# A four-layer graph network: the second aggregation's run totals go through linear rows, the decoder's stages are taken oldest first

## The diff under test

- Second aggregation: the totals of each pair are stored by SyncE to `t_run2` as linear rows; the carry between partitions is added there. GpSimd only gathers.
- Encoder: `late_pool` writes `t_run2` to `t_sum` during this stage, and the load of a block's sums waits for the groups it needs. GpSimd's addition of the own rows is gone: ScalarE writes `h`, scaled once more by `dis`, to `hb`, and TensorE adds it to the sums by a second product with the identity, in the place of the plain transpose.
- `late_pool` (both uses) splits a group's eight writes into two and six, with the wait for the group before between them.
- Decoder: on every engine the stages of the software pipeline run oldest block first, and a block's own rows are loaded before the wait for its groups.

```diff
@@ -207,6 +207,7 @@
         t_d = dram("t_d", (T, P, D))
+        t_run2 = dram("t_run2", (T * P + P, D))
         t_run3 = dram("t_run3", (T * P + P, H2))
...
@@ -375,7 +376,10 @@
         need = sb("need", [1, NB + 1], I32)
-        gs3 = dense[:, 9 * KD:9 * KD + SLOTS * GROUP * H2].rearrange("p (u c f) -> p u c f", u=SLOTS, c=GROUP)
+        gs3 = [dense[:, 9 * KD + i * GROUP * H2:9 * KD + (i + 1) * GROUP * H2].rearrange("p (c f) -> p c f", c=GROUP)
+               for i in range(SLOTS)]
+        gs2 = [t.rearrange("p k c f -> p (k c) f")[:, 0:GROUP, :] for t in (g, tot)] \
+            + [xT.rearrange("p w (a f) -> p (w a) f", f=D)]
         below = dense[0:1, 0:(NB + 1) * NGROUP].rearrange("p (b g) -> p b g", b=NB + 1)
...
@@ -422,15 +426,16 @@
         E2 = phase("edge", NPAIR, "ring joined bn mv var std rs sc nb h", GP)
-        R2 = phase("runs", NPAIR, "first second", SC)
+        R2 = phase("runs", NPAIR, "first second", SW)
         Z2 = phase("last_runs", 1, "made close total last:16")
-        L2 = phase("node", NB + 1, LN + "nb join h add dz scal tr trc mm relu mm2 y",
+        GL = {n: [m * len(range(u, NGROUP, SLOTS)) for u in range(SLOTS)] for n, m in (("load", 16), ("scat", 16 * GROUP))}
+        G2 = phase("late", NGROUP, "index written2", GL)
+        L2 = phase("node", NB + 1, LN + "nb join h sc2 dz scal tr trc mm relu mm2 y",
                    {"ld": slots(16), "lda": slots(16), "sto": slots(16), "stx": slots(16)})
...
         Z3 = phase("last_runs", 1, "made close total last:16")
-        G3 = phase("late", NGROUP, "index written",
-                   {n: [m * len(range(u, NGROUP, SLOTS)) for u in range(SLOTS)] for n, m in (("load", 16), ("scat", 16 * GROUP))})
+        G3 = phase("late", NGROUP, "index written3", GL)
         L3 = phase("node", NB + 1, "sc own scal tr trc d1 d1c d2 xb x3",
...
@@ -571,31 +576,37 @@
-        def late_pool(gp, s, runs, target, rows):
+        def late_pool(gp, s, written, runs, target, rows):
...
             def load(r, u):
...
                     gp.sem_inc(tick, 1)
-                gp.dma_start(rows[:, u, :, :].rearrange("p c f -> p (c f)"),
+                gp.dma_start(rows[u].rearrange("p c f -> p (c f)"),
                              runs[bass.ds((r * SLOTS + u) * GE, GE), :].rearrange("(p c) f -> p (c f)", c=GROUP)) \
...
-            def write(r, u):
+            def begin(r, u):
                 gp.wait_ge(s["index"].sem, s["index"].after(r * SLOTS + u + 1))
...
                 gp.sem_inc(tick, 1)
-                for c in range(GROUP):
+                write(u, 0, 2)
+
+            def go_on(r, u):
+                write(u, 2, GROUP)
+
+            def write(u, lo, hi):
+                for c in range(lo, hi):
                     gp.indirect_dma_start(target, bass.IndirectOffsetOnAxis(ap=gq[:, u, c:c + 1], axis=0),
-                                          rows[:, u, c, :], None, bounds_check=N - 1, oob_is_err=False) \
+                                          rows[u][:, c, :], None, bounds_check=N - 1, oob_is_err=False) \
                         .then_inc(s["scat"][u].sem, 16)
...
             def landed(r, u):
                 gp.wait_ge(s["scat"][u].sem, s["scat"][u].after((r + 1) * 16 * GROUP))
-                gp.sem_inc(s["written"].sem, 1)
-            group_loop(gp, (load, 0), (write, 1), (landed, 2))
+                gp.sem_inc(written.sem, 1)
+            group_loop(gp, (load, 0), (begin, 1), (landed, 2), (go_on, 1))
...
         def carry_pool(gp, s, z, runs, total):
...
@@ -892,14 +903,19 @@
             end_phase(sp, SP)
-            pair_loop(sp, (clear(t_yacc, zrow[:, :, 0:H2], E2["h"]), 0))
+
+            def keep_runs2(p):
+                sp.wait_ge(R2["second"].sem, R2["second"].after(p.q + 1))
+                sp.dma_start(t_run2[0:T * P, :].rearrange("(p t) f -> p t f", t=T)[:, bass.ds(p.q * 2, 2), :],
+                             tot[:, p.k, :, :]).then_inc(R2["keep"][p.k].sem, 16)
+            pair_loop(sp, (clear(t_yacc, zrow[:, :, 0:H2], E2["h"]), 0), (keep_runs2, 1))
             sp.wait_ge(CL["zeroed"].sem, CL["zeroed"].after(32 * NCLEAR))
...
             def enc_load(r, u, p):
...
                 if needed(b - SLOTS + 1):
-                    sp.wait_ge(L2["add"].sem, L2["add"].after(b - SLOTS + 1))
+                    sp.wait_ge(L2["h"].sem, L2["h"].after(b - SLOTS + 1))
                 if needed(r):
...
@@ -914,13 +930,17 @@
                     sp.wait_ge(L2["tr"].sem, L2["tr"].after(b - SLOTS + 1))
+                    sp.sem_inc(tock, 1)
+                groups = sp.value_load(need[0:1, bass.ds(b, 1)], min_val=1, max_val=NGROUP)
+                sp.wait_ge(G2["written2"].sem, G2["written2"].after(groups))
+                sp.sem_inc(tock, 1)
                 sp.dma_start(ain2[u][0:p], rows_of(t_sum, b, p)).then_inc(L2["lda"][u].sem, 16)
...
             def enc_store(r, u, p):
...
                 sp.dma_start(rows_of(t_y, b, p), yout[u][0:p]).then_inc(L2["sto"][u].sem, 16)
-            node_loop(sp, (enc_load, 0), (enc_sums, 1), (enc_store_x, 1), (enc_store, 6))
+            node_loop(sp, (enc_load, 0), (enc_store_x, 1), (enc_store, 6), (enc_sums, 1))
             stored(sp, L2, 16)
...
@@ -938,11 +958,11 @@
                     sp.sem_inc(tock, 1)
+                sp.dma_start(yown[u][0:p], rows_of(t_y, b, p)).then_inc(L3["lda"][u].sem, 16)
                 groups = sp.value_load(need[0:1, bass.ds(b, 1)], min_val=1, max_val=NGROUP)
-                sp.wait_ge(G3["written"].sem, G3["written"].after(groups))
+                sp.wait_ge(G3["written3"].sem, G3["written3"].after(groups))
                 sp.sem_inc(tock, 1)
                 sp.dma_start(yin[u][0:p], rows_of(t_yacc, b, p)).then_inc(L3["lda"][u].sem, 16)
-                sp.dma_start(yown[u][0:p], rows_of(t_y, b, p)).then_inc(L3["lda"][u].sem, 16)
...
             def dec_load(r, u, p):
...
@@ -954,7 +974,7 @@
                 sp.dma_start(rows_of(out, b, p), oa[u][0:p]).then_inc(L3["sto"][u].sem, 16)
-            node_loop(sp, (dec_sums, 0), (dec_load, 1), (dec_store, 4))
+            node_loop(sp, (dec_store, 4), (dec_load, 1), (dec_sums, 0))
             stored(sp, L3, 16)
...
@@ -1034,23 +1054,16 @@
             gath2 = rows_pool(gp, E2, t_xs[0:N, :], gx)
-            ends2, close2 = run_pool(gp, R2, R2["second"], t_sum, tot, Z2, msg[:, 0, 0, :])
-            pair_loop(gp, (gath2, 0), (ends2, 4))
-            close2()
+            pair_loop(gp, (gath2, 0))
+            carry_pool(gp, R2, Z2, t_run2, msg[:, 0, 0, :])
             end_phase(gp, PO)
-
-            def enc_add(r, u, p):
-                b = r * SLOTS + u
-                gp.wait_ge(L2["h"].sem, L2["h"].after(b + 1))
-                gp.wait_ge(L2["lda"][u].sem, L2["lda"][u].after(r * 16 + 16))
-                gp.tensor_tensor(ain2[u][0:p], ain2[u][0:p], h2[u][0:p], ALU.add).then_inc(L2["add"].sem, 1)
-            node_loop(gp, (enc_add, 0))
+            late_pool(gp, G2, G2["written2"], t_run2, t_sum, gs2)
             end_phase(gp, PO)
...
             end_phase(gp, PO)
-            late_pool(gp, G3, t_run3, t_yacc, gs3)
+            late_pool(gp, G3, G3["written3"], t_run3, t_yacc, gs3)
             end_phase(gp, PO)
...
             def edge_rows(p):
@@ -1431,7 +1444,7 @@
             def e2_sums(p):
                 v.wait_ge(E2["h"].sem, E2["h"].after(p.q + 1))
-                run_sums(v, R2, p, tot, g[:, p.k, 0, :], g[:, p.k, 1, :])
+                run_sums(v, R2, p, tot, g[:, p.k, 0, :], g[:, p.k, 1, :], 0, "keep")
             run_start(v, Z2, tot)
...
@@ -1453,12 +1466,14 @@
                 v.wait_ge(L2["sc"].sem, L2["sc"].after(b + 1))
+                nc.vector.tensor_tensor(sc[0:p, u, :], sc[0:p, u, :], dsl[0:p, u, :], ALU.mult).then_inc(L2["sc2"].sem, 1)
+                v.wait_ge(L2["sc2"].sem, L2["sc2"].after(b + 1))
                 nc.vector.scalar_tensor_tensor(out=nbi[0:p, u, :], in0=mv[0:p, :, 0], scalar=-1.0, in1=sc[0:p, u, :],
...
             def enc_scale(r, u, p):
                 b = r * SLOTS + u
-                v.wait_ge(L2["add"].sem, L2["add"].after(b + 1))
+                v.wait_ge(L2["lda"][u].sem, L2["lda"][u].after(r * 16 + 16))
                 nc.vector.tensor_tensor(ain2[u][0:p], ain2[u][0:p], norm_of(u, p, D), ALU.mult).then_inc(L2["scal"].sem, 1)
...
             def norm_of(u, p, width, slot=dsl):
@@ -1519,7 +1534,7 @@
                     .then_inc(L3["x3"].sem, 1)
-            node_loop(v, (dec_scale, 0), (dec_bias, 2), (dec_x3, 3))
+            node_loop(v, (dec_x3, 3), (dec_bias, 2), (dec_scale, 0))
             end_phase(v, VE)
...
             def score_ring(p):
@@ -1676,7 +1691,7 @@
             end_phase(pe, PE)
-            run_close_tensor(pe, R2, Z2, tot, D)
+            run_close_tensor(pe, R2, Z2, tot, D, carry)
             end_phase(pe, PE)
...
             def groups(p):
@@ -1686,10 +1701,12 @@
             def enc_turn(r, u, p):
...
                 pe.wait_ge(L2["scal"].sem, L2["scal"].after(b + 1))
```

(12 more changed lines are left out.)

## The program it belongs to

```python
h = relu(layernorm(x))
# gcn_conv: own row and the rows of the incoming edges, each scaled by dis[row] * dis[col]
z = relu(segment_sum((h @ W_enc1)[row] * norm, col) + b_enc1)
z = relu(segment_sum((z @ W_enc2)[row] * norm, col) + b_enc2)   # 64 features
z = relu(z @ W_dec1 + b_dec1)
x = x + (z @ W_dec2 + b_dec2)
```

## Baseline

| what | us |
| --- | --- |
| median of 3 runs | 9432.7 (9422.4 to 9512.02) |
| the profiled execution's own time | 9414.48 |
| its span in the trace | 9412.9 |
| second aggregation: from the closing product of the first one to its own | 4080.4 to 5256.3 |
| encoder: last `y` of a block starts | 6106.3 |
| third aggregation: its closing product | 6680.9 |
| decoder: last result of a block starts | 7468.9 |

### Profiler output for the unedited kernel

One profiled execution on the slowest core, in us unless ns is written; L12 is line 12 of the kernel. 1 busy time (PEld: TensorE's weight loads), 2 busy tenths in 40 slices (PEclk: granted clock), 3 DMA queues, 4 the chain that ended last, 5 costly groups with the idle time before them and its releaser, 6 DMA issues. The chain is left out here.

```text
span 9412.9 us, 111888 instructions
## 1 busy us (share of the span) xinstructions
PE 3906.8 (42%) x20397; PEld 2973.2 (32%) x20397; DVE 5436.1 (58%) x22618; ACT 2664.9 (28%) x6456; POOL 5075.5 (54%) x4605
## 2 busy tenths in 40 slices
PE   7004555556678888830000367600067622222000
PEld 1003333345567777720000255500045411111000
DVE  8666555569966566654444799822146644444544
ACT  0670000037622222211111466500012233333222
POOL 0007888854455555556666422266687155556466
PEclk9556665568888888865555688855579855555555
DMA  8893222258822222223333688711168622222333
GB/s 232 325 344 51 41 41 41 41 148 276 257 63 65 64 66 64 67 76 82 83 82 83 210 287 287 239 45 45 52 208 300 223 81 81 81 80 82 90 113 104
DMA packets 1089037, 1223.37 MB, mean 130 GB/s; under 512 B 216684, under 2 KB 904332, under 8 KB 1078454
## 3 DMA queue, kind: packets, MB, share of 16 engines
q1 hardware_dynamic: 896116, 950.65, 31.8%
q0 software_dynamic: 192848, 271.96, 12.4%
HBM read 655.18 MB, written 594.58 MB: 133 GB/s over the span
## 5 line engine op out<-in xcount | busy, mean ns | idle before, releaser
L616 POOL DMA_INDIRECT dense<-t_xs,gidx x784 | 777.1, 991 | 693.6 <-DVE gidx L1375 449.4
L1672 PE MATMUL ps<-w,dense 128*128 128x128 f32 x6272 | 954.2, 307 | 137.4 <-issue 135.4
L746 ACT ACTIVATE dense<-dense,nbi,sc 128x128 f32<-128x128 f32 x2370 | 936.5, 482 | 239.3 <-DVE nbi L1349 167.6
L1672 PEld LDWEIGHTS ps<-w,dense 128*128 128x128 f32 x6272 | 850.1, 214 | 214.7 <-issue 174.0
L450 POOL DMA_INDIRECT g<-t_src,gidx x398 | 401.8, 1010 | 775.2 <-DVE keyr L484 654.1
L1395 DVE SCALAR_TENSOR_TENSOR dense<-xT 128x256 f32<-128x256 f32 x1568 | 544.2, 419 | 474.4 <-ACT xT L1826 357.5
L651 PE MATMUL ps<-tot,share 128*128 128x128 f32 x4 | 1.5, 486 | 1776.8 <-DVE tot L640 1175.5
L468 POOL DMA_INDIRECT t_acc<-tot,sidx x392 | 637.5, 1626 | 146.2 <-issue 129.9
L1060 POOL DMA_INDIRECT g<-out_rows,gidx x392 | 374.7, 956 | 573.2 <-DVE didx L1529 458.4
L651 PEld LDWEIGHTS ps<-tot,share 128*128 128x128 f32 x4 | 1.0, 313 | 1777.1 <-issue 1777.1
L527 PE MATMUL ps<-ident,keyr 128*128 128x128 f32 x394 | 118.1, 398 | 1051.5 <-DVE seq L497 562.3
(11 more groups left out here) (287 smaller groups left out, 12063.6 us busy)
## 6 DMA issues: line engine op xcount, KB each, us to landing
dense<-t_xs SPq DMA_DIRECT2D x78, 1320.0 KB
dense<-in_x SPq DMA_DIRECT2D x156, 640.0 KB
t_xs<-dense SPq DMA_DIRECT2D x98, 528.0 KB, 7.3
t_xs<-hb SPq DMA_DIRECT2D x78, 660.0 KB
t_sum<-dense SPq DMA_DIRECT2D x98, 512.0 KB
t_src<-dense SPq DMA_DIRECT2D x78, 640.0 KB
t_acc<-dense SPq DMA_DIRECT2D x78, 640.0 KB
dense<-t_acc SPq DMA_DIRECT2D x78, 640.0 KB
```

What stands on the lines that cost most here:

```text
L616: gp.indirect_dma_start(rows[:, p.k, c, :], None, table, bass.IndirectOffsetOnAxis(ap=gidx[:, p.k, c:c + 1], axis=0)) \
L746: i = nc.scalar.activation(out_t[0:p, k, 0:D], in_t[0:p, k, :], ACT.Relu, bias=bias[0:p, k:k + 1], scale=scale[0:p, k:k + 1])
L1672: i = nc.tensor.matmul(ps[:, o:o + P], xm[:, p.w, k, c * P:(c + 1) * P], w1[:, k, :], start=False, stop=(k == R - 1))
```

## On the chip

Faster: a run takes 3.4% less time than it did.

The kernel after takes 9172.77 us (median of 10 runs, 9090.61 to 9277.95) where the kernel before takes 9455.99 (10 runs): a ratio of 0.966, with a 95% interval of 0.961 to 0.972. Some executions of either kernel are slower than its others, and each ratio here is that of the fast ones (all ten against all ten would give 0.970). The profiled execution took 9173.7 us, its span is 9172.1; before it was 9412.9.

What follows compares the result with a forecast made beforehand. The prediction took GpSimd's issue, then VectorE, to bound the second aggregation, and transfers at 290 GB/s the encoder. Its terms: 9433 - 510 + 215 (encoder) - 10 (decoder) = 9128 us, between 9020 and 9250.

Steps and rivals of the forecast that it cites:

- the term for the encoder: Encoder: extra traffic and a late start give back 215 us in all, 1060 us in place of 845.
- the size of that gain: Second aggregation: without GpSimd's two writes a pair, 3.4 us for each of 196 pairs, 666 us instead of 1176, 510 less.
- 177 us for 51 MB more at 290 GB/s: Encoder: the totals are loaded and written once more, 25.7 MB each, at the transfers' pace of 290 GB/s.
- late start: Encoder: 392 writes take about 590 us; the tenth block needs a third, so it starts some 100 us late.
- VectorE's relief: Encoder: VectorE, 95 of 100 us busy, no longer shares time with GpSimd's addition; no microseconds were credited.
- TensorE's load: Encoder: ten more products a block, some 2 us of a block that will take 12, still under the transfers' pace.
- the 10 us for the decoder: Decoder: its new order and the earlier report of a group give 10 us.

## Review

### Why the prediction was right, and where it was not

**The outcome.** 9128 us were forecast, 9173 measured, and the kernel takes 0.966 of the time of before. The main cause is the second aggregation: it went from 1176 to 667 us, because GpSimd no longer issues two indirect writes for each of the 196 pairs. That its issue set the pace is shown, not only argued: with one of the two writes left out of the kernel before the stage took 917 us, 1.32 us less a pair, which is one indirect DMA's 1.0 us of work and the 0.3 us between two. The encoder then gave 267 us back. That the sum came within 45 us is in part luck: the term for the encoder left out two effects of opposite signs.

**Right: the size of that gain.** The prediction took GpSimd as the limit and VectorE as the next one, at the 3.3 us that two pairs were apart where nothing held VectorE up, and forecast 666 us at 3.4 us a pair. After, the pairs are 3.1 to 3.5 us apart, VectorE is busy 81 of 100 us, and the stage takes 667. Reading the next limit from a place in the timeline where the present one is absent gave the number.

**Mis-sized: the encoder, +215 forecast, +267 measured, and its make-up was wrong.** The step was "177 us for 51 MB more at 290 GB/s, and a late start, part of it covered", with nothing for VectorE's relief. The late start came as forecast (some 100 us: the first result of the encoder starts 178 us into the stage, 70 before). Two things were missed, with opposite signs.

- VectorE's relief is worth about 104 us. With only the own rows moved from GpSimd to TensorE, and no late writes, the encoder took 746 us in place of 850. The prediction saw that VectorE was 95% busy, but took the transfers at 290 GB/s for the limit. They weren't: they reach 334 GB/s when VectorE doesn't hold them up. VectorE spent 2.74 us a block on a copy of ten elements that takes 0.17 us after the change; GpSimd's addition took 2.89 us. The Trainium skill ("SBUF — State Buffer", section "SBUF: two separate sides") says that VectorE and GpSimd have one pair of ports in common, which one of them holds for a whole instruction while the other waits; on VectorE's side it names instructions in a two-port mode, or with two inputs in that memory. By that rule a tiny copy that starts during GpSimd's addition lasts until its end, and the trace agrees: the copy starts 0.1 to 0.2 us after the addition and ends within 0.03 us of it, block after block.
- The late writes cost about 370 us in the encoder (1117 less 746), not 215. What the prediction didn't know is that TensorE stalls beside them: in 150 us of the trace of after it starts 128 products, where 1031 were started in the 200 us before, the signals that its results are ready come up to 45 us after the products' starts in place of 0.3 to 0.4, and the transfers fall from 316 to 126 GB/s. Neither the wait for the groups nor the written rows bring this about: with the sums loaded from a finished table, without the wait, the encoder took 1112 us, and with no row of totals written it took 1266. When the last late write was issued, after 621 us, 26 of 79 blocks were done; with the own rows added on VectorE, where the stalls are shorter, it was 36 to 44. Those 10 to 18 blocks at 9.4 us each, 94 to 170 us, are my estimate of what the stalls take beyond those of that variant; the rest of the 370 us is left with the late start and the extra traffic, as in the prediction. The trace of before could have warned of it: its decoder already runs beside late writes, and there TensorE's signals come up to 16 us after their products, while in its encoder, without late writes, none takes over 0.5 us.

**Wrong: TensorE's load.** The prediction counted ten more products a block, 2 us. A plain transpose stands as one product in the trace, a float32 product as two: a block's turns went from 10 to 40, and from 1 to 2 us to 4.4 us. TensorE became the limit of the encoder: it was busy 650 of 650 us with the own rows on it and no late writes, and 95% after the last late write in the kernel after. That load also goes with longer stalls: with the own rows added on VectorE instead, 36 products a block in place of 66, TensorE's latest signals in three traces come 5.5 to 22 us after their products in place of 45 and 53, 36 to 44 blocks are done when the last late write is issued, and the encoder takes 994 to 1037 us. That kernel takes 0.957 of before (0.950 to 0.965), against 0.966 (0.961 to 0.972) for the change as it is; the intervals overlap, so it is the stage, 80 to 123 us shorter, that shows the gain.

**Not shown: the 10 us for the decoder.** It took 802 us and in a second trace 767, with 788 before. Over all traces it took 788 to 858 us in three with the old order and 721 to 802 in seven with the new one, which speaks for a gain. But the new order was never undone alone, and the scatter is larger than the term.

**What stays open.** Why TensorE's results come late. Shown is when: while GpSimd issues the late DMAs, whether their rows land or not. In the encoder no signal of nine traces takes over 1 us without them. In the encoder a block of 66 products goes with longer delays than one of 36, but it isn't a condition: with 36 products a block the signals are up to 22 us late, in the decoder of before, which needs 33 and has late writes beside it, up to 16 us, and in the same decoder in the run with one write of the second aggregation left out 52 us. Whether the number of products counts, their kind or TensorE's load, and whether it is GpSimd's indirect DMAs or its loads of the groups, wasn't told apart. The length of TensorE's loop isn't it: with the own rows on VectorE and a body of 216 products, more than the 198 of the kernel after, the latest signal took 5.5 us. ScalarE and VectorE follow TensorE: where its signals are late, they mostly go on within 0.1 us of them. The Trainium skill ("SBUF — State Buffer", section "SBUF: two separate sides") says that TensorE and ScalarE never wait for another engine at their ports to the on-chip memory; by that rule the stalls don't arise there, which no run here shows or denies.

### What to carry to other kernels

Where a stage is set by one engine's queue of indirect DMAs, count them: each is worth its work and the gap behind it, here 1.3 us, and the next limit can be read from a place in the timeline where the first is absent. Before moving work into a stage that "is at the transfers' pace", ask of each engine above 90% what it is busy with; a small operation with a long duration is a wait in disguise. And moving an addition to TensorE as float32 products costs four times the instructions of the transposes it replaces; look for an engine that has room first. Where GpSimd's DMAs are to run beside a busy TensorE, look in a trace where they already do, and compare the start of a product with the moment at which the engine behind it goes on.

### What the runs showed of the hardware

- While GpSimd issues indirect DMAs and loads beside a dense float32 stage, TensorE can fall from a product each 0.11 us to one each 0.7 to 2.1 us, for tens of microseconds, at 69 to 126 GB/s of transfers. The signal of a product can come 5 to 88 us after its recorded start in place of 0.3 to 0.4, and the engines behind it wait for that signal; in the encoder none took over 1 us without such DMAs. The granted clock is at its lower level (0.51, 1.2 GHz) in the hole. It had been 1.0 for 72 us; the first gap of 1.8 us begins at 5096.4 and the clock falls at 5098.3, after it. In the encoder of before, which has stretches at the lower level too (mean 0.82), no signal takes over 0.5 us, so the clock doesn't explain the stalls.
- A VectorE copy of 10 elements a partition lasted 2.74 us beside a GpSimd addition of 2.89 us on tiles in on-chip memory, ending with it, and 0.17 us without it.
- Transfers of the encoder reached 334 GB/s with TensorE as the limit, and 348 GB/s together with the late writes, where 290 had looked like their limit.
